# Moving the late expert weights' load to the end of the routing stage and to GpSimd's queue, in a fused audio-tower kernel

### What is the reference?

```python
def _L1_ffn_ref(hidden_states, router_w, router_b, w1, w2, w3):
    x = hidden_states.reshape(-1, h)
    route = jax.nn.softmax(hidden_states @ router_w + router_b, axis=2)
    max_prob = jnp.max(route, axis=2).reshape(-1, 1)
    max_ind = jnp.argmax(route, axis=2).reshape(-1)
    out = jnp.zeros_like(x)
    for e in range(N_EXPERTS):
        mask = (max_ind == e)[:, None]
        xe = jnp.where(mask, x, 0.0)
        oe = jax.nn.silu(xe @ w1[e]) * (xe @ w2[e]) @ w3[e]
        out = out + jnp.where(mask, oe, 0.0)
    out = out.astype(jnp.bfloat16) * max_prob
    return out.reshape(s, b, h)
...
h = h + _L1_attn_ref(_layernorm(h, axis=-1), ...)
h = h + _L1_ffn_ref(_layernorm(h, axis=-1), ...)
```

### What does the change do?

SyncE no longer issues the four loads of the late weights after attention's last v product. GpSimd issues them, through its own queue, after the last scatter into `routed` has landed. The counting of the early experts in `w_ready`, which came ahead of the wait for the last scatter, now comes behind those four issues. And SyncE's pad writes wait for one thing more: that the scatters of tiles 0 to 30 have landed.

```diff
@@ sync @@
-            sp.wait_ge(a_v, 4 * TILES)
-            for e, landed in w_late.items():
-                load_weights(sp, slice(e, e + GE), landed)
             sp.wait_ge(pads_ready, 1)
             sp.wait_ge(pads_placed, 1)
+            sp.wait_ge(r_scattered, 16 * (TILES - 1))
             for e in range(NE):
                 at = sp.value_load(pads_at[0:1, e:e + 1], min_val=0, max_val=NE * CAP)
@@ gpsimd @@
-            def mark_weights(landed, es):
+            pool.wait_ge(r_scattered, 16 * TILES)
+            for e, landed in w_late.items():
+                load_weights(pool, slice(e, e + GE), landed)
+            for landed, es in ((w_early, range(EARLY)), *((landed, range(e, e + GE)) for e, landed in w_late.items())):
                 pool.wait_ge(landed, 64)
                 for e in es:
                     pool.tensor_tensor(out=w_spare[:, e:e + 1], in0=half[:, :], in1=half[:, :], op=ALU.add).then_inc(w_ready, 1)
-            mark_weights(w_early, range(EARLY))
-            pool.wait_ge(r_scattered, 16 * TILES)
-            for e, landed in w_late.items():
-                mark_weights(landed, range(e, e + GE))
```

### Where does the old version spend its time?

One profiled execution on the slowest core, in us unless ns is written; L12 is line 12 of the kernel. 1 busy time (PEld: TensorE's weight loads), 2 busy tenths in 40 slices (PEclk: granted clock), 3 DMA queues, 4 the chain that ended last, 5 costly groups with the idle time before them and its releaser, 6 DMA issues. The chain is left out here.

```text
span 1208.1 us, 31084 instructions
## 1 busy us (share of the span) xinstructions
PE 1025.9 (85%) x9342; PEld 770.1 (64%) x9375; DVE 796.9 (66%) x2640; ACT 842.8 (70%) x2673; POOL 363.6 (30%) x1095
## 2 busy tenths in 40 slices
PE   3667999899999999999998999999998653999995
PEld 2445666666666666666666666666665432888885
DVE  2355677777777777777777777777776533455553
ACT  1435888888888888888888888888887541343332
POOL 1112333333333333333333333333333211122222
PEclk9977999999999999999999999999999755999999
DMA  6126111111111111111111111111111403122121
GB/s 224 32 77 182 43 44 39 38 38 38 38 45 38 38 38 50 42 43 45 41 38 38 38 38 42 41 38 38 38 54 35 120 7 125 47 61 56 56 58 42
DMA packets 74255, 65.85 MB, mean 55 GB/s; under 512 B 39341, under 2 KB 63696, under 8 KB 74096
## 3 DMA queue, kind: packets, MB, share of 16 engines
q1 hardware_dynamic: 64832, 49.81, 13.8%
q0 software_dynamic: 3680, 9.38, 2.2%
q10 hardware_dynamic: 5712, 6.29, 1.8%
HBM read 36.80 MB, written 28.95 MB: 54 GB/s over the span
## 5 line engine op out<-in xcount | busy, mean ns | idle before, releaser
L1189 DVE SCALAR_TENSOR_TENSOR conv_lo<-xT_lo,c_taps,conv_lo 128x248 f32<-128x248 f32 x192 | 89.8, 467 | 22.4 <-ACT xT_hi L898 22.4
L1134 ACT ACTIVATE e_tanh<-bank_a 128x512 f32<-128x512 f32 x34 | 20.3, 598 | 91.9 <-PE bank_a L590 91.9
L1084 ACT ACTIVATE p<-bank_b,max 128x62 f32<-128x62 f32 x384 | 81.4, 352 | 0.0
L498 POOL TENSOR_TENSOR var_y<-ssq_y,c_eps 128x1 f32<-128x1 f32 x32 | 6.1, 189 | 241.0 <-ACT f_sq L1054 241.0
L590 PE MATMUL bank_a<-e_xT,w_now 128*128 128x128 f32 x544 | 70.3, 283 | 7.0 <-DVE e_gate L1463 2.8
L590 PEld LDWEIGHTS bank_a<-e_xT,w_now 128*128 128x128 f32 x544 | 64.8, 195 | 16.2 <-issue 11.4
L590 PE MATMUL bank_a<-c_wv,a_xT 64*64 64x384 f32 (+1 forms) x512 | 74.0, 503 | 0.0
L590 PE MATMUL bank_a<-a_xT,c_wq 64*128 64x128 f32 (+1 forms) x512 | 72.2, 283 | 0.0
L590 PE MATMUL bank_a<-c_wo,oT 128*128 128x192 f32 x384 | 70.3, 334 | 0.6 <-ACT oT L898 0.6
L590 PE MATMUL bank_a<-a_xT,c_wk 64*128 64x128 f32 (+1 forms) x512 | 70.1, 283 | 0.0
L990 ACT ACTIVATE p<-bank_a,max 128x62 f32<-128x62 f32 x256 | 55.6, 329 | 19.2 <-DVE max L1249 19.2
(11 more groups left out here) (260 smaller groups left out, 3028.9 us busy)
## 6 DMA issues: line engine op xcount, KB each, us to landing
rel_scores<-rel_tok SPq DMA_DIRECT2D x32, 492.0 KB, 2.6
rel_skew<-rel_scores SPq DMA_DIRECT2D x64, 124.0 KB, 3.0
x_tok<-in_x SPq DMA_DIRECT2D x32, 187.5 KB
e_rest<-routed SPq DMA_DIRECT2D x34, 97.0 KB
e_tok<-routed SPq DMA_DIRECT2D x34, 96.0 KB, 1.9
routed<-pad_rows SPq DMA_DIRECT2D x8, 386.0 KB, 3.7
w_sb<-in_w ACTq DMA_DIRECT2D x1, 3072.0 KB, 12.1
w_sb<-in_w ACTq DMA_DIRECT2D x2, 1024.0 KB, 14.0
```

The costliest lines, as they stand in the source:

```text
L498: pool.tensor_tensor(out=var[k][:, :], in0=ssq[k][:, :], in1=c_eps[:, width:width + 1], op=ALU.mult).then_inc(var_eps[k], 1)
L1084: last = nc.scalar.activation(p1[:, h, 0:T], src[:, at * T:(at + 1) * T], ACT.Exp, bias=max1[:, mx:mx + 1])
L1134: nc.scalar.activation(e_tanh[:, :], pa0[:, :], ACT.Tanh, scale=0.5).then_inc(e_tanhr, 1)
L1189: c.mark(v.scalar_tensor_tensor(conv_lo[:, :, :], xT_lo[:, :, k:k + PAIRS], c_taps[:, 0, k:k + 1], conv_lo[:, :, :], ALU.mult, ALU.add))
```

### How long did it take before?

| | |
|---|---|
| time, median of 3 runs | 1210.02 us (1209.96 to 1210.6) |
| profiled execution's own time | 1209.96 us |
| its span | 1208.1 us |
| TensorE busy in the span | 1025.9 us (85%) |
| GpSimd busy in the span | 363.6 us (30%) |
| 936 to 952 us: DMA share, rate | 0.81, 214 GB/s |
| 1004 to 1018 us: DMA share, TensorE busy | 0.67, 3.71 us of 14.00 |
| 1060 to 1100 us: TensorE busy | 39.09 us of 40.00 |
| late weights: issued, median to landing | SyncE's queue, from 936.0 us; 9.5 us (2 x 1024 KB), 10.9 us (2 x 512 KB) |

### What was expected?

Where the change acts, DMA was taken to set the pace, not compute. The terms 3.8 + 1.7 + 0.5 - 0.3 summed to 5.7 us more, so 1215.7 us, range 1213.0 to 1223.0 us.

### Faster or slower?

Run time went up by 0.8%.

The changed kernel takes 1220.57 us (median; 1218.9 to 1223.4) beside 1210.97 us for the kernel before on the same chip: 9.6 us more, a ratio of 1.008 with a 95% interval of 1.0065 to 1.0095. The profiled execution took 1219.23 us with a span of 1217.4 us, 9.3 us over the span of before.

What follows compares the result with a forecast made beforehand.

Steps and rivals of the forecast that it cites:

- the pads' wait: Pad writes before the expert steps: also waiting for tile 30's scatter, they are released at 1006.6, not 1002.8; 3.8 us.
- the only case named that led so high: GpSimd's four weight-load issues ahead of the early experts' release: if each took 3 us, the delay would be 7 us.
- The late release of the early experts: After the last scatter: GpSimd releases them only behind four weight loads, about 5.4 us; expected 1 to 2 us, summed as 1.7.
- The output scatters: Expert steps: GpSimd can scatter no result until the late weights land, near 1041 to 1044; mostly hidden, 0.5 us added.
- What is given back: Loop at 936 to 952 us: 3 MB less traffic, pace nearly unchanged; at most 0.5 us, counted as 0.3 us.
- The way in which the time could have stayed the same: Pad writes land 1 us sooner, loop's tail gains 1.5 us, issues hidden: 1211.5 us; within 0.2% 0.06, faster 0.03.

### Why was the prediction right on direction and range, and where it was wrong?

**What the prediction said.** 1215.7 us (1213.0 to 1223.0), slower with chance 0.91: 3.8 us for the pads' wait, 1.7 us because GpSimd releases the early experts only behind four weight loads, 0.5 us because GpSimd cannot scatter results until the late weights land, less 0.3 us given back. Measured: 1220.6 us, 9.6 us slower. The direction held, for the pads' wait gave it rightly. That the range held is luck: the only case named that led so high was GpSimd taking 3 us for each issue, and it took 0.65 to 0.82; what filled the range was a wait that no term had. The sum, 5.7 us, was 3.9 us short.

**The main cause.** The first expert step needs one load of rows, 96 KB, before TensorE can start. In the kernel before nothing is in flight beside it, and it lands in 1.9 us. The change puts 3 MB of weights on the same 16 DMA engines at that very moment, and it lands in 8.8 us: 6.9 of the 9.6 us. The pads' wait is the rest. With the pads' wait alone, the weights loaded early as before, the kernel took 1214.2 us, and the row loads 1.9 to 2.5 us. With the weights held back until the first row load had landed, that one took 2.0 us, but the third took 8.2 and the kernel 1222.0.

**The pads' wait** was read rightly: the release of the pad writes was seen to move from the known places of the pads to the landing of tile 30's scatter, which sets 2.7 us in the trace (the first row load of the expert steps is issued at 1025.45 in place of 1022.75) and 2.1 us in the kernel with this wait alone (ratio 1.0017, 1.0001 to 1.0032). The forecast of 3.8 us was somewhat high: the first pad write goes out 2.95 us later (1007.20 against 1004.25). Of the missing 0.85 us, 0.3 is this execution being ahead when the pads' places were known, 0.1 the scatter landing in 2.66 us in place of 2.8, and 0.4 SyncE taking 0.99 us in place of 1.40 from its first read of the places to its first pad write.

**The late release of the early experts** was priced at 1.7 us and cost nothing. The four issues took 2.9 us, not the 5.4 taken from the scatter's 1.04 us, and VectorE's copies ended at 1027.4 us, 8.5 us before the first expert product at 1035.8. Had the row load landed in its old 1.9 us, that product would have started at about 1028.8 (an estimate: issue at 1025.45, 1.9 us, and the 1.5 us from there to the product in the kernel before), still behind the copies. With the same weights issued by ScalarE and the early experts released 3.8 us sooner, the row load still took 7.4 us and the kernel 1219.2.

**The output scatters** do not wait for the late weights, which were priced at 0.5 us: these were counted at 1038.2 us, and the first output scatter's turn comes at 1049.2.

**What is given back**, 0.3 us for the traffic that is gone from 936 to 952 us, is not shown. In the changed kernel's trace the pads' places are known 0.3 us earlier, but that moment lies anywhere between 999.4 and 1005.6 us in the traces of the eight kernels measured, which hardly differ up to there. The way in which the time could have stayed the same (pad writes landing 1 us sooner, the loop's tail gaining 1.5 us; by its own terms 1211.3 us, not 1211.5) came to 0.3 us each: the last pad write took 2.96 us in place of 3.26.

**The step that failed** is that the new loads were priced by what issues them and by what waits for them, never by what else needs the DMA engines then. The prediction had the late weights take 11 to 14 us to land, right behind the last scatter, and the first row load issued in the same microseconds; it left that row load at its old 1.9 us without a word, and it took 8.8. A number that should have warned was there: a scatter into the table lands in 2.8 us in the median but took 5.0 when the pad writes, also about 3 MB, started beside it. The prediction used this for the scatter ("without pad writes beside it") and not for the row load.

**What is left open** is how an engine orders the two queues. A row load landed in 1.9 us with nothing beside it, in 4.6 us behind 768 KB, 7.3 us behind 1.5 MB, and 7.4 to 8.8 us with 3 MB issued about when it was. The time grows with what is ahead. Wherever 1.5 MB or more was in flight, the row load that was caught moved no packet for 3.5 us or more after its issue (5.2 with ScalarE issuing; about 1 us alone), while 0.8 to 1.5 MB of weights went ahead of it, and then all 144 within 2 to 5 us beside the rest. That is neither a strict queue (with ScalarE issuing, the row load landed about 5 us ahead of the last weights) nor turns that are fair from the start. Cutting the weights into sixteen loads did not free it (4.6 us for the first row load, 8.7 us for the second, 1224.2 us in all). Why some steps take 5.5 us in place of 4.9, one in the trace of the kernel before and none to seven in the others, was not looked into. Nor did any run have the weights' new place without the pads' wait: that the two parts add up rests on the kernel with the wait alone and on the trace.

### What carries over to other kernels?

Before moving a large transfer, list the small loads that an engine will wait for while it is in flight: a 96 KB load that takes 1.9 us alone took 7 to 9 us beside 3 MB, whether GpSimd's or ScalarE's queue issued the 3 MB; cut into sixteen loads, they let the first through in 4.6 us and held up the second for 8.7. Delaying the bulk past the first small load only passes the stall on if the next ones have less slack than the bulk has length; put bulk where small loads have slack, as the kernel before did at 936 us, in a pipelined loop with work at hand: TensorE was busy for 12.88 us of 936 to 952 with the 3 MB there, and for 12.69 us without. When an experiment leaves the time unchanged, look where the wait is now before taking it for a refutation.

### What did the runs show of the hardware?

With the weights held back until the first row load had landed, TensorE waited 3.9 us for the third one, and the wait cost more than itself: the granted clock was 1.00 before it and 0.58 in the 2.5 us behind it, and the step behind the wait took 6.75 us in place of 4.9. With the weights cut into sixteen loads and held back in the same way, the step behind the wait took 6.75 us too.

The engines were equally full (0.9 and more) in two phases of the weight loads at quite different rates: about 370 to 420 GB/s for the loads that fill all 128 partitions, and about 205 GB/s for the others, which write 64 (0 to 63 for w1, 64 to 127 for w2). The Trainium skill ("SBUF — State Buffer", "Door 1: The DMA port swizzle") says that either half reaches only half of the ports, and the trace agrees. The first row load's wait spans such a slow phase (about 1029 to 1032 us), and some half of its packets moved in it; that bytes in flight are worth more time in such a phase may be part of why half the bytes did not mean half the delay, but no run separates it.
